# Cross attention of a decoder layer: 64x64 score tiles on compact block-diagonal keys, row sums from a ones column, one normalisation per tile

**Trace summary.** How to read it: one execution, slowest core, us unless ns; L and a number is a source line. 1 busy time by engine, 2 the same in 40 slices (tenths; PEclk the granted TensorE clock), 3 DMA queues, 4 the chain that set the end, 5 groups by cost and what they waited for, 6 DMA issues and landing times.

```text
span 358.3 us, 7849 instructions
## 1 busy us (share of the span) xinstructions
PE 328.8 (92%) x2702; PEld 272.3 (76%) x2702; DVE 254.9 (71%) x520; ACT 248.5 (69%) x635; POOL 203.6 (57%) x185
## 2 busy tenths in 40 slices
PE   0788999999999999999999999999778889978896
PEld 0576878998889988899888998888763444466886
DVE  5999876766658566576665856757598998877744
ACT  1657798897797887889779778777623566646540
POOL 9757883765475476376547547657314687852100
PEclk9999999999999999999999999999989999999899
DMA  7780120111012002011100201032400000000002
GB/s 227 174 205 3 30 90 2 30 47 40 0 29 88 0 29 88 0 29 43 45 0 29 88 0 31 1 42 27 53 0 2 0 3 3 0 2 2 0 29 90
DMA packets 22051, 14.33 MB, mean 40 GB/s; under 512 B 10632, under 2 KB 22032, under 8 KB 22032
## 3 DMA queue, kind: packets, MB, share of 16 engines
q1 hardware_dynamic: 22032, 14.08, 15.5%
HBM read 11.98 MB, written 1.05 MB: 36 GB/s over the span
## 4 chain that ended last, share of the span: by engine, by line
PE 70%; DVE 15%; ACT 5%; issue 4%; POOL 3%; DMA 1%; SPq 0%; ACTq 0%; POOLq 0%; DVEq 0%
PE banks L789 21%; PE banks L854 12%; PE banks L838 11%; PE banks L823 7%; PE banks L802 5%; PE banks L976 3%; PE banks L812 3%; PE banks L1010 2%; DVE xn L1109 2%; DVE fhm_lo L1375 2%; POOL xprobs L554 2%; DVE sin_t L1166 1%; DVE xsc L1318 1%; DMA xr<-in_x 1%; PE banks L1035 1%
## 5 line engine op out<-in xcount | busy, mean ns | idle before, releaser
L475 POOL TENSOR_TENSOR qk<-cos_t,sin_t 128x512 f32<-128x512 f32 x64 | 82.4, 1287 | 79.3 <-DVE sin_t L1166 79.3
L1164 DVE TENSOR_TENSOR cos_t<-banks,cst 128x512 f32<-128x512 f32 x64 | 43.9, 686 | 37.3 <-ACT swapped L626 37.2
L634 ACT ACTIVATE expd<-masked,nmax 128x64 f32<-128x64 f32 x128 | 43.1, 337 | 13.4 <-DVE nmax L1177 13.1
L625 ACT ACTIVATE swapped<-banks 64x512 f32<-64x512 f32 x64 | 38.1, 595 | 15.5 <-PE banks L789 14.7
L1166 DVE TENSOR_TENSOR sin_t<-swapped,cst 128x512 f32<-128x512 f32 x64 | 47.8, 747 | 0.0
L789 PE MATMUL banks<-xT_hi,wqk_hi 128*128 128x512 f32 x128 | 43.2, 419 | 1.0 <-ACT xT_hi L602 0.7
L1197 DVE TENSOR_TENSOR ao_lo<-banks,ao_hi 128x512 fp32r<-128x512 f32 x32 | 22.1, 691 | 26.6 <-ACT ao_hi L658 26.6
L789 PE MATMUL banks<-xT_lo,wqk_hi 128*128 128x512 f32 x128 | 40.1, 394 | 0.0
L789 PE MATMUL banks<-xT_hi,wqk_lo 128*128 128x512 f32 x128 | 39.9, 393 | 0.0
L626 ACT ACTIVATE swapped<-banks 64x512 f32<-64x512 f32 x64 | 37.8, 590 | 0.8
L823 PE MATMUL banks<-probsT,vals 128*128 128x128 f32 x256 | 34.1, 276 | 3.9 <-ACT probsT L645 2.2
(11 more groups left out here) (151 smaller groups left out, 769.5 us busy)
## 6 DMA issues: line engine op xcount, KB each, us to landing
w_st<-in_L_attn_w_qkv SPq DMA_DIRECT2D x24, 256.0 KB, 3.2
wo_st<-in_L_attn_w_out SPq DMA_DIRECT2D x8, 256.0 KB, 2.7
xr<-in_x SPq DMA_DIRECT2D x4, 256.0 KB, 3.7
kblk<-kT SPq DMA_DIRECT2D x16, 64.0 KB, 3.2
out<-xn SPq DMA_DIRECT2D x8, 128.0 KB, 1.8
cx<-in_ctx SPq DMA_DIRECT2D x3, 256.0 KB, 6.6
xn<-in_L_ffn_A SPq DMA_DIRECT2D x1, 512.0 KB, 4.0
xn<-in_L_ffn_B SPq DMA_DIRECT2D x2, 256.0 KB, 5.1
```

The source lines that it names most:

```text
L475: pool.tensor_tensor(qk[h][i][:, :], cos_t[i][:, :], sin_t[i][:, :], ALU.add).then_inc(qk_roped[i], 1)
L625: act.activation(swapped[i][0:S, :], bk[S:P, :], ACT.Copy)
L634: i = act.activation(expd[h][:, t, :], masked[h][:, t, :], ACT.Exp, bias=nmax[h][:, t:t + 1], scale=1.0, accum_out=rsum[h][:, t:t + 1])
L1164: dve.tensor_tensor(cos_t[i][:, :].rearrange("p (b n) -> p b n", n=S), bk[:, :].rearrange("p (b n) -> p b n", n=S), cos.unsqueeze(1).to_br ...
```

**Starting point.**

| | before |
|---|---|
| median of 3 runs | 359.52 us |
| profiled execution, its own time | 360.13 us |
| its span in the profile | 358.3 us |
| TensorE matmul busy | 328.8 us (92%) |
| VectorE busy | 254.9 us (71%) |
| ScalarE busy | 248.5 us (69%) |
| GpSimd busy | 203.6 us (57%) |

**Computes.**

```python
def _L0_xattn_ref(q, k, v, q_norm_w, k_norm_w, w_out):
    ...
    q = _rms_norm(q, q_norm_w)
    k = _rms_norm(k, k_norm_w)
    ...
    q = q * cos + _rotate_half(q) * sin
    k = k * cos + _rotate_half(k) * sin
    qg = q.reshape(B, N_KV_HEADS, g, T, hd)
    scale = 1.0 / jnp.sqrt(jnp.asarray(hd, q.dtype))
    scores = jnp.einsum('bgnqd,bgkd->bgnqk', qg, k) * scale
    causal = jnp.tril(jnp.ones((T, T), bool))
    scores = jnp.where(causal, scores, jnp.asarray(-1e+30, scores.dtype))
    attn = jax.nn.softmax(scores, axis=-1)
    out = jnp.einsum('bgnqk,bgkd->bgnqd', attn, v)
    out = out.reshape(B, N_HEADS, T, hd).transpose(0, 2, 1, 3).reshape(B, T, C)
    return out @ w_out.T

x = x + _L0_attn_ref(_layernorm(x, axis=-1), L0_attn_w_qkv, L0_attn_w_out)
x = x + _L0_xattn_ref(_layernorm(x, axis=-1), ctx_512, ctx_512, L0_xattn_q_norm_w, L0_xattn_k_norm_w, L0_xattn_w_out)
x = x + _L0_ffn_ref(_layernorm(x, axis=-1), L0_ffn_A, L0_ffn_B, L0_ffn_Wr, L0_ffn_br)
```

**Modification.** A unit now holds the heads of one half of the contraction rows (r = 0 or 1: rows 0 to 63 or 64 to 127, four heads of each k). The key matrix has 4 head blocks per row half instead of 8, so it is half as large; a tile's scores are 8 matmuls of 64 rows by 64 columns by 256, written to two banks. The values have 17 columns per head, the last of them ones, so that the value matmul also gives the row sum; it now has the tokens on the output's rows. The exponentials are transposed unnormalised. Per tile one reciprocal of 128x16 and one product of 128x256 on VectorE normalise, and two transposes and a copy give what the projection reads. The row sums, the reciprocals per unit and GpSimd's products are gone. GpSimd's other work is the same but no longer bound to units. Orders of a few steps around this shift.

```diff
+XQ = XH // XG
+XV = XD + 1
...
-        kblk = sb("kblk", [P, KC, B, HH, S])
-        vblk = sb("vblk", [P, B, XG, 2 * XD])
+        kblk = sb("kblk", [P, KC, B, XQ, S])
+        vblk = sb("vblk", [P, B, XG, 2 * XV])
...
-                    sp.wait_ge(kblk_zeroed, (2, 6)[k])
-                sp.dma_start(kblk[hh * XD:(hh + 1) * XD, k, :, hh, :], kT[g * XD:(g + 1) * XD, :, :]).then_inc(kblk_loaded, 16)
+                    sp.wait_ge(kblk_zeroed, (2, 4)[k])
+                sp.dma_start(kblk[hh * XD:(hh + 1) * XD, k, :, hh % XQ, :], kT[g * XD:(g + 1) * XD, :, :]).then_inc(kblk_loaded, 16)
...
-                pool.memset(kblk[:, 1, i * (B // 4):(i + 1) * (B // 4), :, :], 0.0).then_inc(kblk_zeroed, 1)
+                pool.memset(kblk[:, 1, i * (B // 2):(i + 1) * (B // 2), :, :], 0.0).then_inc(kblk_zeroed, 1)
-                    if mode in ("first", "end") and u in (1, 2):
-                        zero_keys(u - 1 if mode == "first" else u + 1)
+                    if mode == "first" and u in (1, 2):
+                        zero_keys(u - 1)
...
-            for v in range(UNITS):
-                pool.wait_ge(xrec_done, v + 1)
-                if needed(v - 1):
-                    pool.wait_ge(xpT_ps_done, v - 1)
-                pool.tensor_tensor(xprobs_t[v % 2][:, :, :], xsc_t[v % 4][:, :, :],
...
-            def cross_scores(w):
-                t, k = w // 2, w % 2
...
+            def cross_scores(t):
+                if t % 2 == 0:
+                    pe.wait_ge(xqT_copied, t // 2 + 1)
+                if t >= 2:
+                    pe.wait_ge(xsub_done, 2 * t - 2)
+                pair = [bank[2 * (t % 2) + r] for r in range(2)]
+                for r in range(2):
+                    pe.matmul(pair[r][:, :], identb[:, :], xmaskb[:, :].unsqueeze(1).to_broadcast([P, HH, S]),
+                              start=True, stop=False, skip_group_check=True)
+                for k in range(KC):
+                    for r in range(2):
+                        rows = slice(r * S, (r + 1) * S)
+                        for b in range(2):
+                            toks = slice(b * S, (b + 1) * S)
+                            mm = pe.matmul(pair[r][toks, k * D:(k + 1) * D], qT[rows, t, k, toks],
+                                           kblk[rows, k, 2 * t + b, :, :], start=False, stop=True, skip_group_check=True)
                 mm.then_inc(xsc_done, 1)
 
-            def cross_project(t):
-                pe.wait_ge(xao_copied, 2 * t + 2)
+            def transpose_cross(w):
+                pe.wait_ge(xexp_done, w + 1)
+                if w == 0:
+                    pe.wait_ge(ao_lo_done, 4 * PAIRS)
+                if w == 1:
+                    pe.wait_ge(out_added, 2 * PAIRS)
+                if needed(w - 1):
+                    pe.wait_ge(xpT_copied, w - 1)
+                if w in (5, 9):
+                    pe.wait_ge(xqT_copied, w // 4 + 2)
+                if w in (11, 15):
+                    pe.wait_ge(fT_hi_done, (w - 7) // 4)
+                for m in range(HH // 2):
+                    i = pe.transpose(bank[4 + w % 2][:, m * P:(m + 1) * P],
+                                     xsc_t[w % 4][:, 2 * m:2 * m + 2, :].rearrange("p h n -> p (h n)"), ident)
+                i.then_inc(xpT_ps_done, 1)
+
+            def cross_values(w):
+                t, r = w // 2, w % 2
+                pe.wait_ge(xpT_copied, w + 1)
+                if w == 0:
+                    pe.wait_ge(vblk_ready, 4)
+                if r == 0 and needed(t):
+                    pe.wait_ge(xnorm_done, t)
+                for m in range(HH // 2):
+                    g = (m // 2) * 2 + r
+                    cols = slice((2 * g + m % 2) * 2 * XV, (2 * g + m % 2 + 1) * 2 * XV)
+                    for b in range(2):
+                        toks = slice(b * S, (b + 1) * S)
+                        i = pe.matmul(bank[6][toks, cols], xpT_t[w % 2][:, m, toks], vblk[:, 2 * t + b, g, :], start=True, stop=True)
+                i.then_inc(xav_done, 1)
+
+            def transpose_values(t):
+                pe.wait_ge(xnorm_done, t + 1)
                 if needed(t):
                     pe.wait_ge(x2_done, t)
                 else:
                     pe.wait_ge(xqT_copied, 2)
                 for k in range(KC):
-                    i = pe.matmul(bank[7][:, 0:D], xaoT_t[t % 2][:, k, :], wxoT[:, k, :], start=(k == 0), stop=(k == KC - 1))
+                    i = pe.transpose(bank[7][:, k * P:(k + 1) * P], xao_t[t % 2][:, k * HH:(k + 1) * HH, :].rearrange("p h d -> p (h d)"), ident)
+                i.then_inc(xaoT_ps_done, 1)
+
+            def cross_project(t):
+                pe.wait_ge(xao_copied, t + 1)
+                for k in range(KC):
+                    i = pe.matmul(bank[7][:, D:2 * D], xaoT_t[t % 2][:, k, :], wxoT[:, k, :], start=(k == 0), stop=(k == KC - 1))
                 i.then_inc(xproj_done, 1)
...
-            cross_scores(2)
-            pe.wait_ge(vblk_ready, 2)
             for w in range(UNITS):
-                pe.wait_ge(xprobs_done, w + 1)
-                if w == 0:
...
+                transpose_cross(w)
                 if w in (4, 8):
                     pe.wait_ge(xpT_copied, w)
                     queries(w // 4 + 1)
-                if w in (10, 13):
+                if w in (10, 14):
                     pe.wait_ge(xpT_copied, w)
-                    tokens((w - 9) // 4)
-                if w >= 2 and w % 2 == 0:
...
+                    tokens((w - 10) // 4)
+                if w % 2 and w // 2 + 2 < TILES:
+                    cross_scores(w // 2 + 2)
+                if w % 2 and w >= 3:
+                    transpose_values(w // 2 - 1)
+                if w % 2 == 0 and w >= 4:
+                    cross_project(w // 2 - 2)
+                if w >= 1:
+                    cross_values(w - 1)
+            logits(0)
+            cross_values(UNITS - 1)
+            expand(0, 0)
+            cross_project(TILES - 2)
+            transpose_values(TILES - 1)
             expand(0, 1)
...
+            def unit_values():
+
+                dve.wait_ge(vblk_zeroed, 1)
+                for half in range(2):
+                    dve.memset(vblk[half * S:(half + 1) * S, :, :, half * XV + XD:(half + 1) * XV], 1.0).then_inc(vblk_ready, 1)
...
-            for v in range(UNITS + 1):
-                if v < UNITS:
...
+            def cross_max(v):
+                if v % 2 == 0:
+                    dve.wait_ge(xsc_done, v // 2 + 1)
+                dve.tensor_reduce(xmx_t[v % 2][:, :], bank[v % 4][:, :].rearrange("p (h n) -> p h n", n=S), AX_X, ALU.max).then_inc(xmax_done, 1)
+
+            def cross_shift(v):
+                dve.wait_ge(xmax_done, v + 1)
+                if needed(v - 3):
+                    dve.wait_ge(xpT_ps_done, v - 3)
+                dve.tensor_tensor(xsc_t[v % 4][:, :, :], bank[v % 4][:, :].rearrange("p (h n) -> p h n", n=S),
+                                  xmx_t[v % 2][:, :].unsqueeze(2).to_broadcast([P, HH, S]), ALU.subtract).then_inc(xsub_done, 1)
+
+            def cross_normalise(t):
+                av = bank[6][:, 0:XH * XV].rearrange("p (h d) -> p h d", d=XV)
+                dve.wait_ge(xav_done, 2 * t + 2)
+                dve.reciprocal(xrec_t[t % 2][:, :], av[:, :, XD]).then_inc(xrec_done, 1)
+                dve.wait_ge(xrec_done, t + 1)
+                if needed(t - 1):
+                    dve.wait_ge(xaoT_ps_done, t - 1)
+                dve.tensor_tensor(xao_t[t % 2][:, :, :], av[:, :, 0:XD],
+                                  xrec_t[t % 2][:, :].unsqueeze(2).to_broadcast([P, XH, XD]), ALU.mult).then_inc(xnorm_done, 1)
+
+            for v in range(UNITS):
+                cross_max(v)
+                if v in (1, 2, 4, 5):
+                    query_part(2 + v // 4, (v - 1) % 3)
+                if v in (8, 12):
+                    expert_stats((v - 8) // 4)
+                cross_shift(v)
                 if v >= 5 and v % 2:
                     residual((v - 5) // 2)
-                if v in (8, 12, 16):
-                    expert_stats((v - 7) // 4)
-                if v in (10, 14):
+                if v >= 3 and v % 2:
+                    cross_normalise((v - 3) // 2)
+                if v in (9, 13):
                     expert_centre((v - 9) // 4)
...
+            def cross_exp(v):
+                act.wait_ge(xsub_done, v + 1)
+                if v % 4 == 0:
+                    act.wait_ge(qfac_done, v // 4 + 1)
+                act.activation(xsc_t[v % 4][:, :, :], xsc_t[v % 4][:, :, :], ACT.Exp, scale=qfac[:, v // 2:v // 2 + 1]).then_inc(xexp_done, 1)
+
+            def copy_xpT(w):
+                act.wait_ge(xpT_ps_done, w + 1)
+                if needed(w - 1):
+                    act.wait_ge(xav_done, w - 1)
+                act.activation(xpT_t[w % 2][:, :, :], bank[4 + w % 2][:, :].rearrange("p (m n) -> p m n", m=4), ACT.Copy).then_inc(xpT_copied, 1)
+
+            def copy_xaoT(t):
+                act.wait_ge(xaoT_ps_done, t + 1)
```

(110 more changed lines are left out.)

**After the run.** Run time went up by 0.57%.

The changed kernel took 363.81 us (median of 18 executions, 359.82 to 368.2) beside 360.17 us for the kernel before on the same chips (18 executions, 359.11 to 361.75). The ratio is 1.0057, with an interval of 1.0032 to 1.0082: slower by 0.6%, about 2 us. The profiled execution took 363.56 us, with a span of 361.7 us.

The account below looks back on a forecast made before the run. TensorE was taken as the new bound, gaining nothing to 8 us on scores and giving back 8.2 us. Of about 9 us less VectorE work, 4 to 5 us were to reach the end: 355 us, range 350.5 to 360.5.

Parts of the forecast that it names:

- the 9 us forecast: VectorE in the cross attention: 13.8 us of row sums and reciprocals removed, some 5 us added, so about 9 us less work.
- the one from VectorE's work to the time: From VectorE's lost work in the cross attention to the kernel's time: about 4 to 5 us of the 9 reach the end.
- a new wait: VectorE's normalisation of a tile comes only after transposes, a projection and value matmuls of the following unit; no size given.
- the new bound: TensorE in the cross attention: its work hardly falls, and what can be won is the idle time between units.
- the score matmuls: TensorE's scores in 64x64 tiles: about 1 us a tile instead of 2 if row halves overlap, otherwise about as before.
- The other small term: Two more transposes per tile on TensorE, at half of what four cost: 0.3 us a tile, 2.4 us in all.
- the value matmuls: TensorE's value matmuls load 64 weight columns instead of 32: twice their 0.36 us a unit, 5.8 us more over 16 units.
- My strongest way to a slower kernel: Row halves don't overlap, value matmuls cost over twice: TensorE holds units above 3.2 us, about 362 us; chance of slower 0.17.

**Why the prediction was wrong.**

**The main cause: VectorE's freed time became waiting, in a ring that every tile goes round once.** I forecast 355.0 us (350.5 to 360.5); the kernel took 363.8 us, 1.0057 of the one before. The change took 8.8 us of row sums, reciprocals and products from VectorE, about the 9 us forecast; with other products that ran faster, VectorE was busy 10.5 us less from 269 to 322 us, and the first expert matmul, which follows the units, still started at 321.7 us (321.5 before). In the changed order VectorE normalises a tile before it takes the next unit's maximum. For that it needs the value matmuls, which stand on TensorE behind the next transposes and a projection, which wait for an exponential, which waits for VectorE. It waited 9.2 us for projections and 2.9 us for value matmuls, and in the middle of the stage a tile took 6.35 us, beside 5.95 us for the same tiles before. Three runs show it. With the residual addition and the normalisation moved behind the next unit's maximum and subtraction, and no work taken away, the kernel took 358.0 us, 0.9914 of the kernel before, and 5.1 us less than the changed kernel at the same granted clock. (The same edit moved the experts' statistics of two units, 0.97 us each, behind the subtraction; how much of the 5.1 us is theirs was not measured, at most 1.9 us.) With 9.4 us of row sums put back on VectorE ahead of its wait, the changed kernel was 0.2 us slower at equal clock. With the same sums put into the kernel with the later normalisation, that kernel was 4.3 us slower at equal clock.

**The step that failed** is the one from VectorE's work to the time. The prediction said that VectorE meets a new wait, because a tile's normalisation comes only after transposes, a projection and value matmuls of the following unit, and then let 4 to 5 us of the 9 us of removed work reach the end. The wait was named and given no price of its own. It measured 9.2 us for projections and 2.9 us for value matmuls, and nothing of the 9 us reached the end. All its terms stood in the trace of before. From the end of one normalisation: maximum and subtraction 0.68 + 0.68, exponential 0.72, transposes 0.6, projection 0.9, value matmuls 0.7 at my own price, reciprocal and product 0.6, together 4.9 us, plus the layer norm work of about 0.9 us that VectorE has in most tiles between them, and the steps from engine to engine, 0.02 to 0.04 us each. That is an estimate of about 6 us, beside the 5.95 us a tile that the kernel before took in the middle of the stage (the prediction had 3.1 us a unit, 6.2 us a tile, as the mean of the whole stage), so hardly anything of the 9 us could arrive there. That TensorE would be "the new bound" was wrong too: it stood idle for 7.7 of the 53 us from 269 to 322 us.

**Right, by the trace: the score matmuls.** I forecast about 1 us a tile if the row halves overlap as well, and 2 us before. The chain has 1.02 us for the 16 passes of a tile (64 rows by 64 columns by 256), where a projection's 4 passes of 256 columns take 0.87 us; one after the other 16 would take 3.5 us, so between three and four ran at once. The Trainium skill, TensorEngine Tiling (Array Packing), section Tiling Modes, says that four 64x64 tiles work independently, and this trace agrees. The other small term held as well: two more transposes a tile, put at 0.3 us, took 0.26 to 0.44 us on the chain.

**Right in direction, too high in size: the value matmuls.** I put them at twice 0.36 us a unit; they took 0.59 to 0.61, 1.65 times. My strongest way to a slower kernel was that TensorE's own work would hold every unit. It didn't: TensorE's busy time from 269 to 322 us fell from 47.1 to 45.3 us, part of it at half clock, and with half of the value matmuls left out, which saves 0.24 us a unit, the kernel gained 1.9 us at equal clock. That is what the one block in each tile's ring explains (0.24 x 8), and not the 3.8 us of all 16.

**Missed: the end of the stage.** Two waits that I didn't look at add up behind the last unit. In the changed order TensorE's projection of the last tile but one stands behind the experts' first matmuls, and VectorE's choice of the expert behind the residual addition that waits for it. The masks start 9.3 us after the first expert matmul instead of 6.0 us (321.45 to 327.46 us before). With that projection first the kernel took 360.6 us, 1.0 us less than the changed kernel at equal clock; that is of the size of the 1.3 us by which the changed kernel is slower than the one before at equal clock.

**Open: the granted clock.** The mean clock was 0.9816 instead of 0.9851, which would be another 1.0 us, but the difference is 1.5 times its error, so the change is not shown to lower the clock. In the profiled execution of the changed kernel TensorE stood idle from 312.0 to 313.7 us, and while it was busy again its clock fell to 0.50, which is 1.2 GHz of 2.4, and did so once more at about 321.6 us:

```profile
312.00:313.00 1.00, 0.00 (x0) 1.00 0.00 0
313.00:314.00 1.00, 0.32 (x3) 1.00 0.00 0
314.00:315.00 1.00, 1.00 (x10) 0.91 0.00 0
315.00:316.00 1.00, 1.00 (x4) 0.50 0.00 0
...
321.00:322.00 1.00, 1.00 (x19) 0.82 0.00 0
322.00:323.00 1.00, 1.00 (x3) 0.50 0.00 0
```

(TensorE's busy time, then the granted clock, by the us.) Between 270 and 335 us the clock of the kernel before stayed at 1.00, though TensorE stood idle for 1.7 us there too, up to 317.3 us:

```profile
316.00:317.00 1.00, 0.00 (x0) 1.00 0.00 0
```

At half clock the six passes of the first expert group took 2.86 us instead of 1.39. The Trainium skill, TensorE: Matmul & The Clock Gate, section "What's actually happening", has a gate that follows how busy the engine was of late. The first fall agrees with it. The idle time in the kernel before had no fall behind it, and the second fall came after more than 7 us in which TensorE is shown fully busy, with transposes, value matmuls of 34 columns and router matmuls of 8. What brings a fall stays open: with small matmuls put into two of the gaps, the mean clock stayed at 0.982 and the median at 363.5 us.

**What to carry to other kernels.**

When work is taken from the fullest engine, write down the new order and go round every loop between the engines once, with the durations of the trace; if the loop is as long as the present pace of the tiles, the gain is nil until one step is moved a unit later. Here such a move was worth 5.1 us and the removed work alone nothing. Take the present pace between like points in the middle of the stage, not from its first to its last instruction. And where single executions differ in granted clock, compare at equal clock before a difference of 1 us is given to the code.

**What the runs showed of the hardware.**

- VectorE's product of a 128x256 tile with two per-partition scalars (L1109 before, L1135 after) took 0.78 us on average in the kernel before, where GpSimd was busy beside it, and 0.41 us in the changed kernel, where it mostly wasn't (both from 269 to 322 us); the weighing of the queries fell from 0.85 us (276 to 318 us) to 0.47 us. With the later normalisation one pair of these products again took 2.22 us instead of 0.73, beside two GpSimd subtractions of 1.28 us (start us, us, engine, line):

```profile
294.23 2.56 POOL L551 TENSOR_TENSOR bT_lo<-bT,bT_hi 128x512 fp32r<-128x512 f32 x2
...
294.72 2.22 DVE L1135 TENSOR_SCALAR xn<-xr,bn,rstd 128x256 f32<-128x256 f32 x2
```

The Trainium skill, SBUF — State Buffer, section "SBUF: two separate sides", has a pair of ports of which whoever comes first, GpSimd or a VectorE instruction that needs both of its read ports, holds it for the whole instruction. These rows agree in outline; that this product is such an instruction no run shows. The faster products were part of what VectorE gained, and I had not counted them.
- On one core the mean granted clock of identical executions ran from 0.963 to 0.995, with times from 368.3 to 359.2 us for the same kernel.
